# Windowed attention in a unit pipeline: attend moved behind k's transposes, weights in seven loads, three shared banks, copy before square

### What does this kernel compute?

```python
def attn_layer(x, Wqkv, qs, ksc, Wo):        # x: (8, 512, 128), 16 heads of 64
    q, k, v = split(x @ Wqkv, 3)             # Wqkv: (128, 3 * 1024)
    q, k = l2norm(q) * qs, l2norm(k) * ksc   # per head
    q = q * cos * scale + rotate_half(q) * sin * scale
    k = k * cos / scale + rotate_half(k) * sin / scale
    out = local_attention(q, k, v)           # windows of 32 see themselves and the one before
    return out @ Wo
for i in range(6):
    x = attn_layer(shift_tokens(x), ...) + x
    x = ffn_layer(shift_tokens(x), ...) + x  # layer norm, W1, a * gelu(gate), W2
```

### Which lines change?

Six edits.

- Attend gets a lag of its own, 10, and stands behind k's transposes of the next pass; it waits for the subtraction (subbed) of the unit scored in the pass before. VectorE's normalisation of its output (o_sb) moves behind the first sum of squares, and its row maximum no longer waits for attend.
- The weights are loaded in seven pieces, six of Wqkv and one of W1, each behind the window copies of one tile.
- The rows of the root steps are 69 and 75 columns wide in place of 66 and 72.
- V's projection takes its bank from the ring of the transposes, which has three banks in place of two.
- ScalarE copies a projection out of PSUM first and squares the copy; GpSimd's cosine product, which is in place, waits for the square.
- The rule that finds the earlier use of a bank follows from the ring of three.

```diff
-V_LAG, M_LAG, T_LAG, P_LAG, O_LAG, WO_LAG = 2, 6, 7, 9, 10, 12
+V_LAG, M_LAG, T_LAG, P_LAG, A_LAG, O_LAG, WO_LAG = 2, 6, 7, 9, 10, 10, 12
-HEADS_W, ROUND_W = 66, 72
-RING = 8
+HEADS_W, ROUND_W = 69, 75
+RING, RAW_PIECES = 8, 7
...
-        P_BANK, T_BANK, S_BANK, W1B = (0, 1, 6), (2, 3), 4, ps[:, 7, :]
+        P_BANK, T_BANK, S_BANK, W1B = (0, 1), (2, 3, 6), 4, ps[:, 7, :]
...
-            T_USES += [("p", n), ("o", n)]
+            T_USES += [("p", n), ("v", n), ("o", n)]
...
-            return T_BANK[T_USES.index((kind, n)) % 2]
+            return T_BANK[T_USES.index((kind, n)) % 3]
...
-            def load_raw(layer):
+            def load_raw(layer, piece):
...
-                sp.dma_start(wqkv_raw[:, :], Wqkv[bass.ds(layer, 1), :, :]...).then_inc(raw_in, 16)
-                sp.dma_start(w1_raw[:, :], W1[bass.ds(layer, 1), :, :]...).then_inc(w1raw_in, 16)
+                if piece == RAW_PIECES - 1:
+                    sp.dma_start(w1_raw[:, :], W1[bass.ds(layer, 1), :, :]...).then_inc(w1raw_in, 16)
+                else:
+                    src = Wqkv[bass.ds(layer, 1), :, piece * 512:piece * 512 + 512]...
+                    sp.dma_start(wqkv_raw[:, piece * 512:piece * 512 + 512], src).then_inc(raw_in, 16)
...
-                    load_raw(layer)
                     load_scales(layer)
                     for t in range(-16, 0):
                         windows(layer * 32 + t, t % 4)
+                        if t + 16 < RAW_PIECES:
+                            load_raw(layer, t + 16)
...
             def attend(g, n):
-                u, h, s, tile = unit(g, n, P_LAG), half(n, P_LAG), slot(n, P_LAG, 2), tslot(n, P_LAG)
+                u, h, s, tile = unit(g, n, A_LAG), half(n, A_LAG), slot(n, A_LAG, 2), tslot(n, A_LAG)
...
                 wait(pe, o_copied, u)
+                wait(pe, subbed, at_most(unit(g, n, T_LAG), NUNITS))
...
                         transposes(g, "k", n, qk[:, slot(n, T_LAG, RING), 1, :], tk)
+                    if live(unit(g, n, A_LAG), NUNITS):
+                        attend(g, n)
...
                         scores(g, n)
-                    if live(unit(g, n, P_LAG), NUNITS):
-                        attend(g, n)
...
-                x = ps[:, P_BANK[kind], :]
-                nc.scalar.activation(sq[:, kind, :], x, ACT.Square).then_inc(squared, 1)
                 wait(act, tk if kind else tq, u - RING + 1)
-                nc.scalar.activation(qk[:, slot(n, 0, RING), kind, :], x, ACT.Copy).then_inc(qk_copied, 1)
+                nc.scalar.activation(y, ps[:, P_BANK[kind], :], ACT.Copy).then_inc(qk_copied, 1)
+                act.wait_ge(qk_copied, 2 * u + kind + 1)
+                wait(act, reduced, 2 * u + kind - 1)
+                nc.scalar.activation(sq[:, kind, :], y, ACT.Square).then_inc(squared, 1)
...
                         dve.wait_ge(scored, u + 1)
-                        if live(unit(g, n, P_LAG), NUNITS):
-                            wait(dve, attended, u - 1)
...
                 pool.wait_ge(qk_copied, 2 * u + kind + 1)
+                pool.wait_ge(squared, 2 * u + kind + 1)
```

More of the change, by code:

```diff
@@ L229, in build @@
                 T_USES.append(("ln", n))
-            T_USES += [("p", n), ("o", n)]
+            T_USES += [("p", n), ("v", n), ("o", n)]
             if n == LNB_AT:
                 T_USES.append(("lnb", n))
-        T_LAGS = {"q": T_LAG, "k": T_LAG, "p": P_LAG, "o": O_LAG}
-        T_COPIED = {"q": cq, "k": ck, "p": cp, "o": co, "ln": clf, "lnb": clb}
+        T_LAGS = {"q": T_LAG, "k": T_LAG, "p": P_LAG, "v": V_LAG, "o": O_LAG}
+        T_COPIED = {"q": cq, "k": ck, "p": cp, "v": v_copied, "o": co, "ln": clf, "lnb": clb}
         def t_bank(kind, n):
-            return T_BANK[T_USES.index((kind, n)) % 2]
+            return T_BANK[T_USES.index((kind, n)) % 3]
         def t_free(e, g, kind, n):
-            i = T_USES.index((kind, n)) - 2
+            i = T_USES.index((kind, n)) - 3
             while True:
@@ L248, in t_free @@
                     done, total = unit(g2, n2_, T_LAGS[k2]) + 1, NUNITS
-                if done <= total:
+                if g2 < 0:
+                    return
+                if 0 < done <= total:
                     break
-                i -= 2
+                i -= 3
             wait(e, T_COPIED[k2], done)
@@ L302, in load_raw @@
                     sp.wait_ge(w1_lo_ready, layer)
-                sp.dma_start(wqkv_raw[:, :], Wqkv[bass.ds(layer, 1), :, :].rearrange("l p n -> p (l n)")).then_inc(raw_in, 16)
-                sp.dma_start(w1_raw[:, :], W1[bass.ds(layer, 1), :, :].rearrange("l p n -> p (l n)")).then_inc(w1raw_in, 16)
+                if piece == RAW_PIECES - 1:
+                    sp.dma_start(w1_raw[:, :], W1[bass.ds(layer, 1), :, :].rearrange("l p n -> p (l n)")).then_inc(w1raw_in, 16)
+                else:
+                    src = Wqkv[bass.ds(layer, 1), :, piece * 512:piece * 512 + 512].rearrange("l p n -> p (l n)")
+                    sp.dma_start(wqkv_raw[:, piece * 512:piece * 512 + 512], src).then_inc(raw_in, 16)
             def load_scales(layer):
@@ L362, in _ @@
                 sp.dma_start(ident[:, :], eye).then_inc(eye_in, 16)
-                load_raw(0)
+                for piece in range(RAW_PIECES):
+                    load_raw(0, piece)
                 for src, dst in ((rot_tables, rot_base[:, :, :, :]), (window_mask, mask_w[:, :, :]),
@@ L443, in project @@
                 u, h, t = unit(g, n, lag), half(n, lag), tslot(n, lag)
-                bank = ps[:, P_BANK[kind], :]
+                bank = ps[:, t_bank("v", n) if kind == 2 else P_BANK[kind], :]
                 if kind < 2:
@@ L451, in project @@
                         pe.wait_ge(wsplit_lo, u // (UPB * BATCH) * 6 + 5 + h)
-                    wait(pe, v_copied, u)
+                    t_free(pe, g, "v", n)
                 lhs = (xh[:, t * 128:t * 128 + 128], xh[:, t * 128:t * 128 + 128], xl[:, t * 128:t * 128 + 128])
@@ L691, in square @@
                 act.wait_ge(projected, 2 * u + kind + 1)
+                y = qk[:, slot(n, 0, RING), kind, :]
+                wait(act, tk if kind else tq, u - RING + 1)
+                nc.scalar.activation(y, ps[:, P_BANK[kind], :], ACT.Copy).then_inc(qk_copied, 1)
+                act.wait_ge(qk_copied, 2 * u + kind + 1)
                 wait(act, reduced, 2 * u + kind - 1)
-                x = ps[:, P_BANK[kind], :]
-                nc.scalar.activation(sq[:, kind, :], x, ACT.Square).then_inc(squared, 1)
-                wait(act, tk if kind else tq, u - RING + 1)
-                nc.scalar.activation(qk[:, slot(n, 0, RING), kind, :], x, ACT.Copy).then_inc(qk_copied, 1)
+                nc.scalar.activation(sq[:, kind, :], y, ACT.Square).then_inc(squared, 1)
             def gate_copy(g, b, layer, n, place):
@@ L737, in body @@
                     if layer is not None and layer + 1 < DEPTH and b == BATCH - 1 and n == UPB - 1:
-                        act.wait_ge(raw_in, layer * 16 + 32)
+                        act.wait_ge(raw_in, layer * 96 + 192)
                         high_weights(layer + 1, 0, (0, 1))
@@ L764, in body @@
                             wait(act, vw_edge[1 - T % 2], (T // 2 - 1 + T % 2) * 32)
-                        nc.scalar.activation(v_sb[:, T % TILES, par, :], ps[:, P_BANK[2], :], ACT.Copy).then_inc(v_copied, 1)
+                        nc.scalar.activation(v_sb[:, T % TILES, par, :], ps[:, t_bank("v", n), :], ACT.Copy).then_inc(v_copied, 1)
                     if n % 2 == 0:
@@ L795, in body @@
                         nc.scalar.activation(gate[:, :, :].rearrange("p a b -> p (a b)"), gate[:, :, :].rearrange("p a b -> p (a b)"), ACT.Gelu).then_inc(gelu_done, 1)
-            act.wait_ge(raw_in, 16)
+            act.wait_ge(raw_in, 96)
             high_weights(0, 0, (0, 1))
@@ L1025, in body @@
                         dve.wait_ge(rot_ready, layer + 1)
[L1026 to L1034, removed]
                     step(g, n, 0)
@@ L1048, in body @@
                     step(g, n, 2)
+                    if live(unit(g, n, O_LAG), NUNITS):
+                        u, s = unit(g, n, O_LAG), slot(n, O_LAG, 2)
+                        dve.wait_ge(attended, u + 1)
+                        dve.wait_ge(inverted, u + 1)
+                        wait(dve, to, u)
+                        O = ps[:, S_BANK:S_BANK + 2, 256:512].rearrange("p b (a c) -> p a b c", a=4)
+                        nc.vector.tensor_tensor(o_sb[:, :].rearrange("p (a b c) -> p a b c", a=4, b=2), O,
+                                                rinv[:, s, :].rearrange("p (a b o) -> p a b o", b=2, o=1).to_broadcast([128, 4, 2, 64]), ALU.mult).then_inc(o_copied, 1)
                     a_times_gate(g, n, 0)
```

### What did one profiled run look like?

One profiled execution on the slowest core, in us unless ns is written; L12 is line 12 of the kernel. 1 busy time (PEld: TensorE's weight loads), 2 busy tenths in 40 slices (PEclk: granted clock), 3 DMA queues, 4 the chain that ended last, 5 costly groups with the idle time before them and its releaser, 6 DMA issues.

```text
span 3573.3 us, 157676 instructions
## 1 busy us (share of the span) xinstructions
PE 3172.1 (89%) x64656; PEld 2544.7 (71%) x64656; DVE 2922.0 (82%) x6588; ACT 2586.0 (72%) x4953; POOL 2874.6 (80%) x2552
## 2 busy tenths in 40 slices
PE   3899998999898999899999899899898899999968
PEld 2777777777677777777777777777677777777745
DVE  7788889888788888788888788888788988888856
ACT  3677777777677778677777677777777777777745
POOL 5998888888788888788888788888888888888700
PEclk9999999999999999999999999999999999999999
DMA  2123222222222222222222222222222222222201
GB/s 87 50 70 88 62 62 64 69 71 76 71 62 62 68 64 65 81 62 63 69 69 65 80 66 62 62 68 65 83 63 64 60 77 64 62 62 62 73 25 39
DMA packets 165670, 235.35 MB, mean 66 GB/s; under 512 B 44006, under 2 KB 64996, under 8 KB 164196
## 3 DMA queue, kind: packets, MB, share of 16 engines
q1 hardware_dynamic: 164964, 225.30, 24.1%
HBM read 21.75 MB, written 2.10 MB: 7 GB/s over the span
## 4 chain that ended last, share of the span: by engine, by line
PE 49%; issue 18%; ACT 16%; DVE 12%; POOL 4%; DVEq 0%; ACTq 0%; DMA 0%; POOLq 0%
PE ps L456 13%; PE ps L463 11%; PE ps L501 5%; PE ps L481 5%; PE ps L575 5%; PE ps L540 4%; ACT qk L696 3%; PE ps L513 3%; DVE t L913 2%; ACT sq L694 2%; DVE roots L939 2%; ACT qT L728 2%; ACT L719 2%; POOL qk L1187 2%; DVE o_sb L1033 1%
## 5 line engine op out<-in xcount | busy, mean ns | idle before, releaser
L1187 POOL TENSOR_TENSOR qk<-qk,rot 128x512 f32<-128x512 f32 x768 | 985.3, 1283 | 139.2 <-ACT qk L696 131.6
L1190 POOL TENSOR_TENSOR qk<-qk,t 128x512 f32<-128x512 f32 x768 | 987.1, 1285 | 81.1 <-DVE t L913 23.3
L1200 POOL TENSOR_TENSOR qk<-qk,roots 128x512 f32<-128x512 f32 x768 | 786.6, 1046 | 10.8 <-DVE roots L985 7.0
L694 ACT ACTIVATE sq<-ps 128x512 f32<-128x512 f32 x768 | 455.4, 593 | 423.2 <-PE ps L456 420.3
L913 DVE TENSOR_TENSOR t<-ps,rot 128x512 f32<-128x512 f32 x768 | 527.2, 686 | 264.9 <-ACT qk L696 258.2
L456 PE MATMUL ps<-wqkv_hi,xh 128*128 128x512 f32 x1152 | 567.7, 493 | 23.7 <-DVE t L913 10.1
L922 DVE TENSOR_REDUCE roots<-sq 128x8 f32<-128x512 f32 x768 | 518.4, 675 | 0.0
L501 PE MATMUL ps<-vw,pT 64*32 64x64 f32 x24576 | 357.6, 224 | 156.7 <-issue 154.4
L463 PE MATMUL ps<-ident,qk 128*128 128x128 f32 x3072 | 468.6, 275 | 25.2 <-POOL qk L1200 11.2
L463 PEld LDWEIGHTS ps<-ident,qk 128*128 128x128 f32 x3072 | 384.7, 142 | 138.5 <-issue 25.0
L754 ACT ACTIVATE pT<-ps 128x512 f32<-128x512 f32 x384 | 228.8, 596 | 328.2 <-PE ps L463 327.1
(11 more groups left out here) (117 smaller groups left out, 6377.8 us busy)
## 6 DMA issues: line engine op xcount, KB each, us to landing
vw<-v_sb SPq DMA_DIRECT2D x1152, 128.0 KB
vw<-v_sb SPq DMA_DIRECT2D x768, 64.0 KB, 2.0
wqkv_raw<-L_ffn_Wqkv SPq DMA_DIRECT2D x6, 1536.0 KB, 6.8
qk<-L_attn_X SPq DMA_DIRECT2D x16, 256.0 KB, 2.7
wo_sb<-L_ffn_Wo SPq DMA_DIRECT2D x6, 512.0 KB, 3.9
out<-t SPq DMA_DIRECT2D x8, 256.0 KB, 2.3
w_raw<-L_ffn_W SPq DMA_DIRECT2D x6, 341.0 KB, 6.9
w_sb<-L_ffn_W SPq DMA_DIRECT2D x12, 57.0 KB
```

Of the source, the lines that this page charges most:

```text
L694: nc.scalar.activation(sq[:, kind, :], x, ACT.Square).then_inc(squared, 1)
L1187: nc.gpsimd.tensor_tensor(x, x, cos, ALU.mult).then_inc(cos_done, 1)
L1190: nc.gpsimd.tensor_tensor(y, y, t2[:, s, kind, :], ALU.add).then_inc(summed, 1)
L1200: nc.gpsimd.tensor_tensor(x, x, r, ALU.mult).then_inc(normed, 1)
```

### What were the times without the change?

| | |
|---|---|
| time, median of 3 runs | 3584.65 us (3578.86 to 3590.77) |
| profiled execution: own time, span | 3575.18 us, 3573.3 us |
| granted TensorE clock, mean | 0.985 of full speed |
| TensorE, VectorE, ScalarE, GpSimd busy | 89%, 82%, 72%, 80% |
| chain that ended last, by engine | TensorE 49%, issue 18%, ScalarE 16%, VectorE 12%, GpSimd 4% |

### Faster or slower?

Run time went down by 1.6%.

The changed kernel took 3525.86 us (median of 4, 3520.18 to 3527.08) against 3583.15 us of the kernel before (median of 4): 57.3 us less, ratio 0.9843 with a 95% interval of 0.9821 to 0.9865. The profiled execution took 3525.28 us, its span 3523.5 us.

What follows compares the result with a forecast made beforehand. TensorE, VectorE and GpSimd were taken to share the limit, with mostly TensorE's 401 us of idle time to win; 75 + 55 + 20 - 96 = 54 us gave 3530 us, range 3450 to 3625.

Steps and rivals of the forecast that it cites:

- Attend apart from scores closes half of the issue gaps, 75 us: TensorE ahead of attend's matmuls: of 156.7 us idle, 154.4 "issue", about half should go with projections and transposes between: 75 us.
- Attend's wait for the subtraction costs 0.5 us in half of the passes, 96 us: TensorE at attend: new wait for VectorE's late subtraction in units with root steps, charged 0.5 us in 192 units: 96 us lost.
- The way to a slower kernel that was named: Attend's subtraction wait: full 1.5 us lost in all 192 units, 288 us against gains of 150, about 3720 us; slower 0.26.
- Copy then square gives nothing net: ScalarE, 72% busy: a wait inside it; rotary starts half a microsecond earlier, GpSimd no earlier: nothing net.
- The wider root rows: nothing: Root steps' rows made wider: predicted to gain or lose nothing.
- Row maximum and p's transposes, 55 us: VectorE's row maximum (163.4 us idle) and p transposes' wait for qT's copy (69.1 us): a quarter won, 55 us.
- seven loads, 20 us: Weights in pieces let window copies through at five layer changes, where attend's longest wait was 8.2 us: 20 us won.

### Why was the prediction right in its total and wrong in most of its terms?

The forecast was 3530 us in 3450 to 3625, and the time was 3525.86 us. Direction and size came out, but the terms did not: large errors cancelled, and that the total came out so near is luck.

**Main cause.** The gain of 57.3 us comes from three edits of which two were charged with nothing: ScalarE copies a projection before it squares it, V's projection shares a ring of three PSUM banks with the transposes, and the root rows are 69 and 75 columns wide. With only these three the kernel took 3525.63 us, 55.8 us below the kernel before, and the full change took 3525.86 us. Ring and order together gave 30.7 us, the widths the other 25. Where the time went is read from TensorE, busy as long as before (3174.1 against 3172.1 us) and idle 49 us less. Its idle time ahead of p's transposes fell from 67.4 to 14.6 us, ahead of the layer norm's transposes from 30.7 to 8.9, and ahead of attend from 156.7 to 143.2; ahead of the projections it rose from 23.7 to 66.1.

**"Attend apart from scores closes half of the issue gaps, 75 us": wrong as a gain.** The idle time put down to issue ahead of attend did fall, from 154.4 to 11.8 us. But with attend back in its old place the kernel took 3519.12 us, no more than the changed one, with 137.3 us of issue there again. The gaps were no free time. Attend in the new place waits 70.5 us for the subtraction, o's transposes wait 17.2 us for o_sb, and TensorE's busy time is 72.7 us higher for the same matmuls. Part of that busy time is visible at W2, the second matrix of the feed-forward layer: its matmuls are busy 156.0 us against 137.6 with attend in its old place. In the changed kernel attend waits 2.10 us at 1855.65, and the six matmuls of W2 behind it take 5.35 us (first fence). With attend in its old place six of the same took 2.74 us at 1846.28 (second fence). The windows of the changed kernel (third fence) give the granted clock as the number behind the instruction counts:

```profile
1855.65 1.17 PE L510 MATMUL ps<-vw,pT 64*32 64x64 f32 x64 [2.10 <-DVE dsub L1112]
1856.75 5.35 PE L549 MATMUL ps<-gate,w_sb 114*128 114x512 f32 x6
```

```profile
1846.28 2.74 PE L548 MATMUL ps<-gate,w_sb 114*128 114x512 f32 x6
```

```profile
1850.00:1856.00 6.00, 3.41 (x75) 2.47 (x74) 3.97 (x6) 5.35 (x11) 5.72 (x6) 0.92 0.00 0
1856.00:1862.00 6.00, 6.00 (x65) 2.71 (x48) 1.98 (x4) 0.00 (x0) 3.73 (x4) 0.51 0.39 101
1862.00:1868.00 6.00, 5.80 (x94) 4.35 (x93) 5.01 (x9) 4.95 (x10) 3.46 (x3) 1.00 0.40 106
```

TensorE worked 3.41 of 6 us, then ran at 0.51, the 1.2 GHz level, for the next six. All five longest pieces of the chain of the changed kernel are such groups, of 5.06 to 5.35 us. Against 2.74 us each that makes some 12 us. But the clock does not account for the 72.7 us as a whole: its mean was 0.983 in the changed kernel and 0.982 with attend in its old place. Where the rest comes from stays open.

**"Attend's wait for the subtraction costs 0.5 us in half of the passes, 96 us": right in kind.** The mechanism was as forecast. The wait was 70.5 us in the changed kernel and 173.2 us with attend moved alone, where the kernel took 3642.72 us, 58.4 us more than before. The way to a slower kernel that was named, 288 us lost for about 3720 us, was oversized, but without its companions this edit does lose.

**"Copy then square gives nothing net": wrong.** With square ahead of copy again and all else changed, the kernel took 3589.22 us, 63.4 us more. The term named the earlier start of VectorE's rotary product, which needs the copy, and gave it no worth, as GpSimd starts no earlier. With the old order VectorE waited 492.3 us for the copies instead of 345.5, finished the subtraction later, and attend waited 150.6 us for it. The same edit alone on the kernel before costs 18.5 us: p's transposes, which reused the bank of qT two places on, waited 85.7 us for its copy instead of 66.6. That this wait is the whole cost is not shown, as the mean granted clock was lower too, 0.978 against 0.985. The ring takes that wait away (12.8 us of idle time there, none of it for qT), and the two give 30.7 us together where one gives 17.0 and the other loses 18.5, at a mean granted clock of 0.978 as well. So with attend in its old place the order is worth 13.7 us on top of the ring; the 63.4 us hold with attend moved, where the subtraction is what it waits for.

**"The wider root rows: nothing": wrong.** The rows of before already showed it: three steps of the inverse square root, on 66 or 72 columns, took 984, 801 and 525 ns on average, where a reduce over twice as many elements takes 291 ns. They stood still until GpSimd's running product ended; with 69 and 75 columns they take 229, 219 and 218 ns, and the last of them is never over 235 ns where it had reached 1343. With the widths alone the kernel took 3563.43 us, 20.9 us less. All three read or write a view of a third of the columns by three, so the outer count goes from 22 and 24 to 23 and 25. No run changed the width and kept the count even, so that it is the odd count, and not the new length or the new place of the rows, is not shown.

The Trainium skill, VectorE: DVE Perf Modes, section "Mode 2×_2P — use both read ports for one tensor", asks for an outermost non-unit dimension that is "even (or odd and equal for src and dst)". By that rule 22 and 24 qualify and 23 and 25 beside a flat row do not; the trace agrees, as the last step's shortest time rose from 195 to 225 ns and its longest fell from 1343 to 235. The Trainium skill, SBUF — State Buffer, section "SBUF: two separate sides", has such an operation and one of GpSimd exclude each other for a whole instruction, and also a VectorE operation with two SBUF inputs against one of GpSimd that reads SBUF. The trace agrees there too: the layer norm's instruction with two SBUF inputs ended at 1778.89 with the product that ended at 1778.86.

In the changed kernel the old widths cost only 4 us (3529.92 us), not told from nothing by the noise. The other edits alone had brought the three steps from 226.4 to 119.3 us; the new widths bring them to 65.3 and lose 44 us again in the layer norm's instruction. The gain of an edit and the loss when it is undone are two numbers here, 21 and 4 us.

**"Row maximum and p's transposes, 55 us" and "seven loads, 20 us": mis-sized.** The 55 us were a quarter of two waits, 163.4 and 69.1 us, which is 58 us. The row maximum's wait fell from 163.4 to 30.1 us, but it belongs to the move of attend, which gained nothing: with attend in its old place the wait was 245.8 us and the kernel no slower. The ring, which frees p's transposes, gave 17.0 us alone. The loads in pieces shorten the longest waits at a layer change, from 6.85 to 8.96 us to under 4.6 us; 3525.63 us without and 3519.12 us with them make 6.5 us, within the noise of the two, and 20 us are outside of it.

### What carries over to other kernels?

Look in the groups for small operations whose mean time is several times what their size asks for, and see in the timeline which other engine's instruction they end with. Here widths larger by three columns, alone, took VectorE from 2922.0 to 2786.2 us of busy time and 20.9 us off the kernel. In a pipeline where three engines are over 80% busy, a gap on the busiest one is only worth something if the wait that replaces it is shorter: price the new wait first. Try edits alone and undone: the order of two ScalarE operations cost 18.5 us alone and was worth 63.4 us in company.

### What did the runs show that was not expected?

- An idle gap put down to issue in the middle of a run of short matmuls vanishes when the run is cut in two (154.4 to 11.8 us, and 8.1 us with the move alone) and returns when it is joined (137.3 us), with no gain in time from closing it. What fills the gap was not tested.
- One instruction on four columns can take 1169 ns on average (the layer norm's, changed kernel) or 246 ns (the same with the old widths). With the new widths too the mean goes from 415 ns (square ahead of copy again) over 569 (attend in its old place) to 1169, so the width alone does not set it; its start beside GpSimd's product does.
- After 2.10 us of waiting TensorE ran some six microseconds at a granted clock of 0.51, and six matmuls took 5.35 us; six of the same took 2.74 us in the kernel with attend in its old place.
